# Layer 1's transposed input in the first graph network: through DRAM and VectorE block transposes instead of TensorE transposes

**Profiler page.** One profiled execution on the slowest core, in us unless ns is written; L12 is line 12 of the kernel. 1 busy time (PEld: TensorE's weight loads), 2 busy tenths in 40 slices (PEclk: granted clock), 3 DMA queues, 4 the chain that ended last, 5 costly groups with the idle time before them and its releaser, 6 DMA issues. The chain is left out here.

```text
span 1721.8 us, 31190 instructions
## 1 busy us (share of the span) xinstructions
PE 1680.1 (98%) x9758; PEld 1599.3 (93%) x9758; DVE 1307.8 (76%) x3062; ACT 723.4 (42%) x1654; POOL 933.5 (54%) x965
## 2 busy tenths in 40 slices
PE   9999999999999999999799999999999999999994
PEld 7989989999999999999699999999999999999994
DVE  5676775866767676775678887988888888888877
ACT  4243343334334333343344444544454454454442
POOL 5354454535435344444465756657566665656743
PEclk9999999999999999999899999999999999999997
DMA  8012120211202112120331130311303013130201
GB/s 264 12 62 62 41 83 3 76 43 40 82 3 82 40 58 61 40 62 26 86 82 20 56 62 19 79 18 55 61 25 87 4 55 61 37 79 2 72 1 37
DMA packets 167287, 91.94 MB, mean 53 GB/s; under 512 B 121664, under 2 KB 161088, under 8 KB 167232
## 3 DMA queue, kind: packets, MB, share of 16 engines
q1 hardware_dynamic: 167232, 91.25, 19.1%
HBM read 66.06 MB, written 25.17 MB: 53 GB/s over the span
## 5 line engine op out<-in xcount | busy, mean ns | idle before, releaser
L1005 PE MATMUL core_bank<-core_w,n_ht 128*128 128x384 f32 x3456 | 619.8, 336 | 2.8 <-DVE n_hb L1311 2.8
L1005 PEld LDWEIGHTS core_bank<-core_w,n_ht 128*128 128x128 f32 x3456 | 600.4, 188 | 3.1 <-DVE n_hb L1311 3.1
L331 PE MATMUL core_bank<-n_ht,core_w 128*128 128x512 f32 x1728 | 407.4, 392 | 1.1 <-DVE core_w L611 1.1
L331 PEld LDWEIGHTS core_bank<-n_ht,core_w 128*128 128x128 f32 x1728 | 325.2, 189 | 67.5 <-POOL n_ht L517 1.8
L1190 POOL TENSOR_TENSOR n_hl<-n_hb,n_hl 128x384 fp32r<-128x384 f32 x256 | 271.6, 1083 | 75.1 <-ACT n_hl L1108 75.1
L555 POOL TENSOR_TENSOR n_hl<-n_hb,n_hl 128x384 fp32r<-128x384 f32 x128 | 119.6, 945 | 207.2 <-ACT n_hl L441 207.2
L652 DVE TENSOR_TENSOR n_n<-core_bank,n_n 128x512 fp32r<-128x512 f32 x192 | 131.8, 688 | 113.2 <-ACT n_n L425 111.8
L354 PE MATMUL core_bank<-core_w,n_ht 128*128 128x384 f32 x1152 | 215.4, 337 | 0.0
L1108 ACT ACTIVATE n_hl<-n_hb 128x384 fp32r<-128x384 f32 x256 | 128.2, 521 | 203.7 <-DVE n_hb L1311 201.8
L425 ACT ACTIVATE n_n<-core_bank 128x512 fp32r<-128x512 f32 x192 | 114.3, 596 | 231.7 <-PE core_bank L331 231.7
L354 PEld LDWEIGHTS core_bank<-core_w,n_ht 128*128 128x128 f32 x1152 | 200.0, 188 | 2.5
(11 more groups left out here) (124 smaller groups left out, 2371.5 us busy)
## 6 DMA issues: line engine op xcount, KB each, us to landing
n_f<-in_x_t SPq DMA_DIRECT2D x48, 256.0 KB, 4.1
core_x<-in_x SPq DMA_DIRECT2D x16, 768.0 KB, 4.6
x<-core_o SPq DMA_DIRECT2D x16, 768.0 KB, 3.7
core_x<-x SPq DMA_DIRECT2D x16, 768.0 KB, 4.5
out<-core_o SPq DMA_DIRECT2D x16, 768.0 KB, 3.6
n_xb<-x SPq DMA_DIRECT2D x60, 192.0 KB, 4.0
core_a<-in_adj SPq DMA_DIRECT2D x32, 64.0 KB, 3.0
n_at<-in_adj_t SPq DMA_DIRECT2D x32, 64.0 KB, 3.0
```

What stands on the lines that cost most here:

```text
L331: last = pe.matmul(ps[:, :], lhsT=W[l][side][a][:, k, c * P:(c + 1) * P], rhs=HT[g][b][:, k, :], start=(k == 0 and j == 0), stop=(k == KC ...
L1005: last = pe.matmul(ps[:, 0:D], lhsT=HT[g][:, a, c, t * P:(t + 1) * P], rhs=W[l][m][b][:, c, :], start=(c == 0 and j == 0), stop=(c == KC - ...
```

**Starting point.**

| what | value |
|---|---|
| median of three executions | 1724.11 us (1722.76 to 1724.36) |
| profiled execution, its time / its span | 1723.51 us / 1721.8 us |
| PE busy | 1680.1 us, 98% |
| DVE busy | 1307.8 us, 76% |
| ACT / POOL busy | 723.4 us, 42% / 933.5 us, 54% |
| granted clock of TensorE | 0.99 of full speed |
| PE waits between 50 and 650 us, all in the first network | one, of 0.3 us |
| transfers | 91.94 MB, mean 53 GB/s |

**Reference program.**

```python
h = x
for l in range(2):
    m_left, m_right = h @ W_left[l].T, h @ W_right[l].T
    u_left, u_right = h @ m_left.T / sqrt(H), h @ m_right.T / sqrt(H)      # per graph
    u = where(i <= j, u_left, u_right) * (adj > 0)                         # masks shortened
    p = exp(u) * adj;  attention = p / (sum(p, 2) + 1e-10)
    ctx = attention @ (h @ W_lin[l].T + b_lin[l])
    h = relu(layer_norm(ctx, ln_a[l], ln_b[l]))
x = layernorm(x + h)        # then the second network
```

**Modification.** Layer 0's result no longer goes through the T jobs. Each tile of O is stored to a DRAM buffer `mid`, and read back by four transfers (two issued by SyncE, two by ScalarE) so that VectorE, with three instructions that transpose 32 x 32 blocks, gets the transposed matrix in SBUF tile F. The columns of layer 0's output are put in another order by the host (weights, bias, gain, beta), so that a block row of `mid` is a run of 384 bytes. F also still holds the transposed x of the next step, whose load is put off until layer 1's input has been split. Two N jobs instead of three go ahead of the C jobs, and the lists of ScalarE, VectorE and GpSimd are put in a new order. The staging tiles of the weights share memory with the read-back tile XB, so that next-network weights come later.

```diff
 # order of TensorE's jobs in an instance (and the same in its body)
-            order += [("N", l, g, i) for i in range(KC)]
+            order += [("N", l, g, i) for i in range(LEAD)]            # LEAD = 2
             order += [("C", pl, pg, t) for t in range(GT)]
-            order += [("N", l, g, i) for i in range(KC, 2 * KC)]
-            order += [("H", l, g, t) for t in range(GT - 1)]
-            order += [("T", nl, ng, c) for c in range(KC)] if nl else []
-            order += [("H", l, g, GT - 1)]
+            order += [("N", l, g, i) for i in range(LEAD, 2 * KC)]
+            order += [("H", l, g, t) for t in range(GT)]
...
+        yg = mid.rearrange("(g t p) d -> g p t d", p=P, t=GT)
+        ybg = mid.rearrange("(g r i) (q n) -> g q i r n", r=GT * P // BLOCK, i=BLOCK, q=P // BLOCK)
...
+        def load_blocks(engine, it, g, part):
+            engine.wait_ge(y_out, (it * PAIR + g + 1) * (GT * 16))
+            for q in part:
+                rows = XB[q * BLOCK:(q + 1) * BLOCK].rearrange("i r c j -> i r (c j)")
+                engine.dma_start(rows, ybg[g][q]).then_inc(xb_in, 16)
...
+            def turn(it, g):                                          # SyncE
+                for t in range(GT):
+                    sp.wait_ge(o_ready, (it * PAIR + g) * GT + (t + 1))
+                    sp.dma_start(yg[g][:, t], O[g][:, t, :]).then_inc(y_out, 16)
+                load_blocks(sp, it, g, range(0, QUARTERS // 2))
 
             def step(it):
                 sp.wait_ge(a_free[0], it + 1)
                 blocks(A[0], ag[(it + 1) * PAIR], a_in[0])
-                for c in range(KC):
-                    sp.wait_ge(xt_lo, (it * PAIR + 1) * KC + c + 1)
-                    load_x_t(it + 1, 0, c)
                 sp.wait_ge(a_free[1], it + 1)
                 blocks(A[1], ag[(it + 1) * PAIR + 1], a_in[1])
+                turn(it, 0)
+                turn(it, 1)
                 sp.wait_ge(p_done, it * (2 * INST) + 2 * INST)
                 blocks(AT[0], atg[(it + 1) * PAIR], a_in[0])
...
+                for c in range(KC):
+                    sp.wait_ge(t_lo, (it * PAIR + 1) * KC + c + 1)
+                    load_x_t(it + 1, 0, c)
...
 # TensorE, first N job of a layer 1 instance
-                            pe.wait_ge(drained, jobs.drained(("T", l, g, k), it))
+                            pe.wait_ge(t_lo, (it * PAIR + g) * KC + k + 1)
...
 # ScalarE, its list of an instance
-                    split_n(it, l, g, range(KC, 2 * KC))
+                    split_n(it, l, g, range(LEAD, 2 * KC))
+                    if nl:
+                        act.wait_ge(xt_made, (it * PAIR + ng) * KC)
+                        load_blocks(act, it, ng, range(QUARTERS // 2, QUARTERS))
                     split_h(it, l, g, 0)
                     split_h(it, l, g, 1)
...
-                    exps(it, l, g)
-                    split_h(it, l, g, 2)
+                    exps(it, l, g, range(0, 1))
                     if nl:
                         split_t(it, nl, ng)
+                    exps(it, l, g, range(1, 2))
                     split_p(it, l, g)
+                    split_h(it, l, g, 2)
                     split_h(it, l, g, 3)
...
 # VectorE
+            def turn(it, l, g):
+                dve.wait_ge(xb_in, (it * PAIR + g + 1) * (QUARTERS * 16))
...
+                for c in range(KC):
+                    dve.transpose(F[:, c, :].rearrange("p (r j) -> p r j", j=BLOCK), XB[:, :, c, :]).then_inc(xt_made, 1)
...
                     if not none_before:
                         factors(it, *before)
-                        ended.update(scale(*before[1:], range(0, 2)))
-                    split_n(it, l, g, 4)
-                    if not none_before:
-                        ended.update(scale(*before[1:], range(2, GT)))
-                    split_n(it, l, g, 5)
+                        ended.update(scale(*before[1:], range(GT)))
+                    for i in range(LEAD, 2 * KC):
+                        split_n(it, l, g, i)
...
-                    mask_scores(it, l, g)
-                    add_bias(it, l, g, 2)
+                    mask_scores(it, l, g, range(0, 1))
+                    if nl:
+                        turn(it, nl, ng)
+                    mask_scores(it, l, g, range(1, 2))
                     if nl:
                         split_t(it, nl, ng)
+                    add_bias(it, l, g, 2)
```

More of the change, by code:

```diff
@@ L119, in __init__, with network0 @@
         self.all_stored = (STEPS + 1) * 16
-def network0(nc, core, x, x_t, adj, adj_t, w_left, w_right, w_lin_t, b_lin, ln_a, ln_b, out):
+def network0(nc, core, x, x_t, adj, adj_t, w_left, w_right, w_lin_t, b_lin, ln_a, ln_b, mid, out):
+    LEAD = 2
+    BLOCK = 32
     def plan():
@@ L130, in plan @@
             pl, pg = divmod((k - 1) % INST, PAIR)
-            nl, ng = following(k)
-            order += [("N", l, g, i) for i in range(KC)]
+            order += [("N", l, g, i) for i in range(LEAD)]
             order += [("C", pl, pg, t) for t in range(GT)]
-            order += [("N", l, g, i) for i in range(KC, 2 * KC)]
-            order += [("H", l, g, t) for t in range(GT - 1)]
-            order += [("T", nl, ng, c) for c in range(KC)] if nl else []
-            order += [("H", l, g, GT - 1)]
+            order += [("N", l, g, i) for i in range(LEAD, 2 * KC)]
+            order += [("H", l, g, t) for t in range(GT)]
         return order
@@ L173, in network0 @@
         scratch, scratch2 = sb("scratch", [P, 8]), sb("scratch2", [P, 4, GT])
-        raw = [sb(f"raw{i}", [P, KC, D]) for i in range(4)]
+        RAW = 4
+        staging = sb("staging", [P, RAW * KC * D])
+        raw = [staging[:, i * KC * D:(i + 1) * KC * D].rearrange("p (k h) -> p k h", k=KC) for i in range(RAW)]
+        XB = staging[:, 0:KC * GT * P].rearrange("p (r c j) -> p r c j", c=KC, j=BLOCK)
         stage = [r[:, :, :] for r in raw] + [o[:, 0:KC, :] for o in O]
@@ L184, in network0 @@
         ht_hi, n_hi = sem("ht_hi"), sem("n_hi")
+        y_out, xb_in, xt_made, t_lo = sem("y_out"), sem("xb_in"), sem("xt_made"), sem("t_lo")
         u_full, u_masked, u_added = sem("u_full"), sem("u_masked"), sem("u_added")
@@ L203, in network0 @@
         WARM = 18
+        def load_blocks(engine, it, g, part):
[3 more added lines that the diff above has]
+                engine.dma_start(rows, ybg[g][q]).then_inc(xb_in, 16)
+        QUARTERS = P // BLOCK
         block = ctx.enter_context(nc.Block())
@@ L212, in next_weight @@
             def next_weight(i):
-                sp.dma_start(raw[i % len(raw)][:, :, :], core.next_mats[i][0].rearrange("(k p) h -> p k h", p=P)).then_inc(core.next_w_in[i], 16)
+                sp.dma_start(raw[(i + 2) % RAW][:, :, :], core.next_mats[i][0].rearrange("(k p) h -> p k h", p=P)).then_inc(core.next_w_in[i], 16)
             def blocks(dst, src, sem):
@@ L251, in _ @@
                 load_x(0, g)
-            for i in range(len(raw)):
-                sp.wait_ge(w_lo, (i + 1) * KC)
+            for i in range(2):
+                sp.wait_ge(w_lo, (i + 3) * KC)
                 next_weight(i)
+            def turn(it, g):
[3 more added lines that the diff above has]
+                load_blocks(sp, it, g, range(0, QUARTERS // 2))
             def step(it):
@@ L259, in step @@
                 blocks(A[0], ag[(it + 1) * PAIR], a_in[0])
-                for c in range(KC):
-                    sp.wait_ge(xt_lo, (it * PAIR + 1) * KC + c + 1)
-                    load_x_t(it + 1, 0, c)
                 sp.wait_ge(a_free[1], it + 1)
                 blocks(A[1], ag[(it + 1) * PAIR + 1], a_in[1])
+                turn(it, 0)
+                turn(it, 1)
                 sp.wait_ge(p_done, it * (2 * INST) + 2 * INST)
                 blocks(AT[0], atg[(it + 1) * PAIR], a_in[0])
-                sp.wait_ge(x_free[0], it + 1)
-                load_x(it + 1, 0)
+                for c in range(KC):
+                    sp.wait_ge(t_lo, (it * PAIR + 1) * KC + c + 1)
+                    load_x_t(it + 1, 0, c)
                 for c in range(KC):
@@ L272, in step @@
                     load_x_t(it + 1, 1, c)
-                store(it, 0)
+                sp.wait_ge(x_free[0], it + 1)
+                load_x(it + 1, 0)
                 sp.wait_ge(p_done, it * (2 * INST) + 2 * INST + 2)
                 blocks(AT[1], atg[(it + 1) * PAIR + 1], a_in[1])
+                store(it, 0)
                 sp.wait_ge(x_free[1], it + 1)
@@ L283, in _ @@
             blocks(A[0], atg[0], core.next_a_in)
-            for i in range(len(raw), len(core.next_mats)):
-                sp.wait_ge(core.next_w_lo, i - len(raw) + 1)
+            for g in range(PAIR):
+                turn(STEPS - 1, g)
+            sp.wait_ge(xt_made, STEPS * PAIR * KC)
+            for i in range(2, RAW):
+                next_weight(i)
+            for i in range(RAW, len(core.next_mats)):
+                sp.wait_ge(core.next_w_lo, i - RAW + 1)
                 next_weight(i)
@@ L303, in start @@
```

(100 more changed lines are left out.)

**After the run.** New time over old: 0.9962, so close to no change.

The changed kernel takes 1717.15 us (median of five executions, 1715.37 to 1719.02) against 1724.11 us: ratio 0.9962, 95% interval 0.9948 to 0.9977. That is 7.0 us less, where 13 were forecast.

A forecast was written before the change was run, and what follows sets the result against it. The prediction took TensorE to bound the first network, so removed work and new waits count in full. Its sum was 1724.1 - 19.7 + 3 + 4 = 1711 us, with 8 chances in 10 between 1702 and 1735.

The forecast's parts named there:

- Transposes removed: T jobs of each instance k = 1 no longer hold TensorE: 1.23 us in 16 instances, 19.7 us less.
- Round trip just in time: Layer 1's input via DRAM ready at 21.1 us after C's start, needed at 21.05: 0.2 us average wait, 3 us in all.
- where the forecast put the doubt: Round trip's stores and loads landing late, 2.3 us behind the estimate: 37 us of waits against 19.7, giving 1741 us.
- the quick end: Read-back loads, with runs of 384 bytes, should be at the quick end; the estimate had them land after 4.0 us.
- GpSimd's late splits: Late load of F delays GpSimd's splits and the normalising in k = 3: about 0.6 us in seven steps, 4 us.

**Why the prediction was wrong in its size.**

The forecast was 1711 us, 13.1 less than before; measured were 1717.15, 7.0 less. The direction and the main cause of the gain held: TensorE bounds the first network, and it no longer holds the 12 transposes of each layer 1 input. With the round trip through DRAM left out, the middle of the first network (from the second instance to the last) is 20.3 us shorter than before. The changed kernel keeps 13.2 of these, and then loses 5.8 us at the start and 1.4 at the handover to the second network; the second network itself is 0.5 us shorter. The profiled span is 6.5 us shorter.

So the missing 6 us lie in the start and the handover, 7.2 us that the sum put at nothing. The late round trip cost more than forecast too, but in the middle other errors made up for it.

The steps, one by one. An interval is the time from the C jobs of one instance to those of the next; a low part is a value less its high part; group 0's result makes its round trip in instances k = 1, group 1's in k = 2.

- Transposes removed, forecast 19.7 us (1.23 in each of 16 instances). An interval without any wait is 1.33 us shorter (26.34 to 25.01), so 21.3 us; right in kind, a little small.
- Round trip just in time, forecast 3 us of waits, 0.2 in each instance. It cost 7.1 us, nearly all of it in the trips of group 0, whose interval stayed 0.8 us too long in the mean (25.82 against 25.01). **This step failed, but not where the forecast put the doubt.** By the forecast's terms the block transposes come 17.7 us after the C jobs; they began at 17.86 for group 0 and 16.77 for group 1. The loads were not at the quick end, as it hoped for runs of 384 bytes (4.2 us in the median). What failed is the low part behind them: the sum counted the first of three instructions and gave the other two no time. In the kernel before these read PSUM and the high part, 0.68 us each without spread. Now they read two SBUF tiles; the first of each three, which starts just ahead of GpSimd's addition, took 0.67 us, and the two behind it, which start beside a running GpSimd instruction, 1.22, while the addition grew from 0.74 to 1.11 us. With the low parts read from PSUM again (other contents, and a product with zero for a maximum with zero; everything else kept) they took 0.67 us, the interval fell from 25.73 to 25.04, and the kernel from 1715.81 to 1709.69 us on the same chip, although the data landed as late as ever. The Trainium skill, in "SBUF — State Buffer", section "SBUF: two separate sides", says that a VectorE instruction with two SBUF inputs and a GpSimd instruction that reads SBUF take turns for a shared port pair, whole instruction by whole instruction. The trace agrees with that: 0.67 us for the one that starts first, 1.22 for the two that start second.
- Group 0 alone is late because its trip begins later, with the scaling, VectorE's last step on O, 7.53 us after the C jobs against 6.97, and because SyncE first issues the next adjacency loads. With those moved behind the trip the interval fell only from 25.73 to 25.48. Either a trip about 1 us quicker, as group 1's, or low parts at full speed hide it all; so the two causes do not add up, and 7.1 us is the price of both together. Why the scaling starts later was not tried; the trace shows VectorE waiting 0.75 us there for a deviation from GpSimd.
- GpSimd's late splits, forecast 4 us in k = 3: not there; that interval is 25.01. In its place the interval from k = 0 is about 0.14 us too long (25.14), 1 us in all, also without the round trip; its cause was not looked for.
- The middle as forecast, 19.7 - 3 - 4 = 12.7 us, is near the measured 13.2 only because these errors cancel. That is luck.
- **What the sum left out altogether is the first and the last instance, and this is the step that made the forecast miss.** It took the new order of ScalarE's and GpSimd's lists as free. At the start ScalarE now waits for the second group's transposed x before it splits any N result. In six profiles with this order its first split came at 15.4 to 16.2 us and the first scores at 28.3 to 31.3 (11.8 and 25.8 before). In three of them TensorE's granted clock also fell during or after its wait behind that split: it was 0.50 to 0.53 for at least 2 us between 16 and 22 us, which is its lower level of 1.2 GHz, and 36 matmuls took 10 to 11 us instead of 8.4. With ScalarE's old order for this one instance the first split came at 12.2 us and the first scores at 26.1, so the order is the main cause of the late start. Some 1.3 us of it stay with the old order too; TensorE then still waits 2.3 us in the second instance for the low part of N, which stands behind VectorE's weight splits. That two N jobs ahead of C instead of three make this wait is argued, not tried.
- At the handover GpSimd now splits the last H result before the deviation that VectorE waits for. Put back in the old order, the stretch fell from 25.20 to 23.81 us (23.79 before), which accounts for the 1.4 us.

The late trip and the handover are shown by runs and traces that moved with their cause. The start is shown by the traces, the old order in one profile against six. In the whole kernel's time neither gain of the old order, at most 2 us each, is clear of the runs' spread.

**What to carry to other kernels.**

When a result moves from PSUM to SBUF, cost again each VectorE instruction that reads it: with two SBUF inputs beside a busy GpSimd it took 1.22 us here instead of 0.67, and two of them in a row on the path add up. Check a just-in-time arrival against every piece the consumer takes, not the first alone. And when the lists of several engines are put in a new order for the steady loop, walk through the first and the last iteration as well: here they gave back 7.2 us of the 13.2 gained.

**What was not expected of the hardware.**

A VectorE instruction with two 128 x 512 float32 inputs in SBUF took 0.67 us where it started just ahead of GpSimd's instruction and 1.22 us where GpSimd's was running; with one input in PSUM it took 0.67 us beside the same GpSimd work. One on 128 x 4 elements took 2.57 us beside GpSimd's split of a 128 x 1152 tile, which ended just before it. A store of 192 KB to DRAM landed after 1.9 us (median), and four loads of 192 KB in runs of 384 bytes after 4.2 us, about the 4.0 us of loads in runs of 128 bytes; the longer runs shortened the issue (0.4 against 1.08 us), not the landing.
